# Dispatch rounds of a mixture-of-experts layer, each held until the round before has landed

### Which function is being tuned?

```python
scores = jax.nn.softmax(x2d @ wg_router.T, axis=-1)
topk_w, topk_idx = jax.lax.top_k(scores, TOP_K)                       # TOP_K = 6
topk_w = topk_w / (jnp.sum(topk_w, axis=-1, keepdims=True) + 1e-20)
...                                                                    # pos_in_e: rank of the token within its expert
C = CAP_FACTOR * (T * TOP_K // E)                                      # 384 rows for each of 32 experts
valid = pos_in_e < C
xe = jnp.zeros((E, C, D), x2d.dtype).at[flat_idx, safe_pos].add(x_rep)
g = jnp.einsum('ecd,edf->ecf', xe, w_gate)
u = jnp.einsum('ecd,edf->ecf', xe, w_up)
ye = jnp.einsum('ecf,efd->ecd', jax.nn.silu(g) * u, w_down)
y_tok = ye[flat_idx, safe_pos] * vmask
y = jnp.sum(y_tok.reshape(T, TOP_K, D) * topk_w[..., None], axis=1)
sh = jax.nn.silu(x2d @ ws_gate) * (x2d @ ws_up) @ ws_down
return y + sh
```

### Which lines change?

Ahead of rounds 2 to 5 GpSimd waits until the eight DMAs of the round before have landed.

```diff
                 for k in range(2):
                     dispatch(k)
                 for n in range(EXP1 + 2):
                     if n + 2 < TOP1:
+                        pool.wait_ge(dispatched[n + 1], 16 * TT)
                         dispatch(n + 2)
                     if n >= 2:
                         combine(n - 2)
```

### What did one profiled run look like?

The page is one execution under the profiler, slowest core; times in us unless marked ns, Lnnn a source line. Parts: engine busy times, 40 slices in busy tenths (PEclk is TensorE's granted clock), DMA queues, the critical chain, the costliest instruction groups (busy, mean ns, idle before and its releaser), DMA issues. The chain is left out here.

```text
span 1202.6 us, 17994 instructions
## 1 busy us (share of the span) xinstructions
PE 1063.7 (88%) x6224; PEld 891.4 (74%) x6224; DVE 748.0 (62%) x1249; ACT 624.1 (52%) x1020; POOL 628.8 (52%) x410
## 2 busy tenths in 40 slices
PE   4799999999999999999985899977868777999990
PEld 3688888888888888888864776644757677999990
DVE  5577764777547775577756644663886344777760
ACT  1466653666536665366642534424323244778870
POOL 2365623666236662366422267732323777878884
PEclk9999999999999999999997999987997887999996
DMA  4000000000001783000002236620200566788863
GB/s 164 1 19 10 18 1 2 18 10 18 1 2 35 174 213 106 1 1 1 1 1 73 92 130 207 223 70 10 92 1 15 194 205 197 196 218 214 204 126 46
DMA packets 46792, 99.57 MB, mean 83 GB/s; under 512 B 13073, under 2 KB 29014, under 8 KB 45040
## 3 DMA queue, kind: packets, MB, share of 16 engines
q1 hardware_dynamic: 30304, 84.02, 22.1%
q0 software_dynamic: 16400, 14.39, 6.7%
HBM read 83.88 MB, written 37.17 MB: 101 GB/s over the span
## 5 line engine op out<-in xcount | busy, mean ns | idle before, releaser
L400 POOL TENSOR_TENSOR at_prob<-at_prob,at_inv_sum 128x1024 f32<-128x1024 f32 x128 | 242.4, 1896 | 304.2 <-DVE at_inv_sum L622 304.2
L665 DVE TENSOR_TENSOR at_pt_l<-ps,at_pt_h 128x512 fp32r<-128x512 f32 x256 | 176.6, 690 | 109.9 <-ACT at_pt_h L589 109.5
L589 ACT ACTIVATE at_pt_h<-ps 128x512 fp32r<-128x512 f32 x256 | 152.7, 598 | 137.5 <-PE ps L510 137.1
L559 ACT ACTIVATE at_prob<-ps,at_neg_max 128x1024 f32<-128x1024 f32 x128 | 142.9, 1117 | 36.5 <-DVE at_neg_max L657 31.4
L657 DVE TENSOR_REDUCE at_neg_max<-ps 128x1 f32<-128x1024 f32 x128 | 155.6, 1216 | 3.6 <-PE ps L40 3.3
L510 PE MATMUL ps<-ident,at_prob 128*128 128x128 f32 x1024 | 153.5, 272 | 1.4 <-POOL at_prob L400 1.0
L510 PEld LDWEIGHTS ps<-ident,at_prob 128*128 128x128 f32 x1024 | 126.2, 139 | 36.3 <-POOL at_prob L400 3.5
L38 PE MATMUL ps<-at_k_h,at_q_h 128*128 128x512 f32 x256 | 120.7, 471 | 3.5 <-ACT at_prob L559 3.5
L38 PE MATMUL ps<-at_pt_h,at_v_h 128*128 128x512 f32 x256 | 103.5, 404 | 4.9 <-DVE at_pt_l L665 4.9
L40 PE MATMUL ps<-at_k_h,at_q_l 128*128 128x512 f32 x256 | 100.8, 394 | 0.0
L40 PE MATMUL ps<-at_pt_h,at_v_l 128*128 128x512 f32 x256 | 100.7, 393 | 0.0
(11 more groups left out here) (288 smaller groups left out, 2574.3 us busy)
## 6 DMA issues: line engine op xcount, KB each, us to landing
e_raw<-in_we SPq DMA_DIRECT2D x32, 624.0 KB, 5.7
f_cw_row<-cw SPq DMA_DIRECT2D x32, 512.0 KB, 4.3
slots<-in_empty SPq DMA_DIRECT2D x4, 3468.0 KB, 58.6
f_x_raw<-slots SPq DMA_DIRECT2D x32, 433.5 KB, 4.3
f_e_raw<-in_we SPq DMA_DIRECT2D x32, 128.0 KB, 2.9
at_wq_raw<-in_wq SPq DMA_DIRECT2D x4, 512.0 KB, 3.3
at_wo_raw<-in_wo SPq DMA_DIRECT2D x4, 512.0 KB, 3.3
x<-in_x SPq DMA_DIRECT2D x2, 512.0 KB, 4.5
```

The costliest lines, as they stand in the source:

```text
L400: nc.gpsimd.tensor_tensor(prob[:, t % RING, :], prob[:, t % RING, :], inv_sum[:, t:t + 1].broadcast_to([P, T]), ALU.mult).then_inc(normed, 1)
L559: nc.scalar.activation(halves(prob[:, t % RING, :]), slot(k), ACT.Exp, bias=neg_max[:, t:t + 1], accum_out=row_sum[:, t:t + 1]).then_inc(e ...
L589: nc.scalar.activation(pt_h[:, e[1] % 2, :], turned(e[1]), ACT.Copy).then_inc(pt_high, 1)
L665: nc.vector.tensor_tensor(pt_l[:, e[1] % 2, :], turned(e[1]), pt_h[:, e[1] % 2, :].bitcast(F32), ALU.subtract).then_inc(pt_split, 1)
```

### How long did it take before?

| | before |
|---|---|
| time, median of three | 1205.68 us |
| profiled execution, its own time | 1204.55 us |
| its span | 1202.6 us |
| TensorE / VectorE / ScalarE / GpSimd busy | 88% / 62% / 52% / 52% |

### What was expected?

The prediction took the dispatch rounds, GpSimd's back-to-back DMAs feeding TensorE, to set the pace from 940 to 1003 us. Three waits add 6.8 us, taken as 6.5: 1205.7 + 6.5 = 1212.2 us; predicted 1212, range 1207.5 to 1216.5.

### Faster or slower?

New time over old: 1.0077, so slower.

| | before | with the waits |
|---|---|---|
| time, median | 1206.15 us | 1215.39 us |
| ratio, 95% interval | | 1.0077 (1.0056 to 1.0098) |
| profiled execution, its own time | 1204.55 us | 1213.85 us |
| its span | 1202.6 us | 1212.0 us |

The ratio is of repeated runs of both on one chip, and compares undisturbed runs: one of the ten times of the kernel before was 2155.56 us and does not count. Times 1206.15 it is 9.3 us, with an interval of 6.8 to 11.8. It lies on the predicted side; the 6.5 us that were forecast are just under that interval.

A forecast was written before the change was run, and what follows sets the result against it.

The forecast's parts named there:

- the predicted side: Whole kernel: slower, 1212 us against 1205.7; chances within 1% 0.90, slower by over 1% 0.07, faster by over 1% 0.03.
- the 6.5 us that were forecast: Waits ahead of rounds 2 to 4: 6.5 us added, all on the path through the sixth expert.
- the core of the argument: Dispatch rounds, 940 to 1003 us: they set the pace; TensorE already idles 4.50 us for the sixth expert's rows.
- what the sixth expert loses is not won back: TensorE after the sixth expert: an expert is ready almost always, 48.97 of 50 us busy, so lost time stays lost.
- the fourth wait: Ahead of round 5: costs nothing; three adds intervene and round 5 starts over 7 us after round 4's last DMA.
- The sum: Waits ahead of rounds 2 to 4: landings of 2.7, 4.9, 3.0 us add 1.5, 3.6, 1.7, together 6.8; 6.5 taken.
- a shrinking second landing: Round 2's landing: its 4.9 us fell together with the tokens' store and may shrink once that round starts later; unsized.
- a wake-up of a few tenths at each wait: GpSimd at each wait: restarting costs a few tenths of a us, working against the shrinking landing.
- The way to the other side: Strongest counter-case: shortest landings (waits cost 3.4 us), TensorE's later waits spared, sixth expert at full clock; about 1204 us.
- The shifted adds: Counter-case, TensorE's later waits for reused row buffers: the moved adds spare it three of about 1 us.
- the sixth expert was to run at full clock: Counter-case, TensorE on the sixth expert: full clock instead of 0.50, saving some 2 us.

### Why was the prediction right, and by how much it was short?

**The main cause.** The change waits for a round's landing before it issues the next, three times with nothing else for GpSimd to do. Each time it sat idle 2.45, 3.58 and 2.52 us where 0.30 us had been, together 7.65 us more, all of it ahead of the sixth expert's rows, for which TensorE was idle already. The trace with the waits has that expert 7.50 us late, counted from the first scatter DMA (the first dispatch). The kernel became 9.3 us slower (95% interval 6.8 to 11.8), and 8.8 us in a second comparison (5.5 to 12.1).

**The lateness of the sixth expert's rows sets the loss.** This was the core of the argument, and the runs bear it out, whether the lateness came from landings or from useless work on GpSimd (fills: it sets a buffer that nothing reads any more to zero):

| kernel | sixth expert later by, us | time lost, us (interval) |
|---|---|---|
| wait ahead of round 5 alone | 0.4 | -0.8 (-3.6 to 1.9) |
| waits ahead of rounds 2, 3, 4 alone | 7.1 | 6.9 (3.9 to 9.9) |
| no waits, four useless fills ahead of round 5 | 6.9 | 4.3 (1.7 to 6.9) |
| the change | 7.5 | 9.3 (6.8 to 11.8) |
| the change, compared again | 8.3 | 8.8 (5.5 to 12.1) |
| no waits, eight useless fills ahead of round 5 | 15.6 | 16.9 (11.6 to 22.2) |
| the change and three more waits, in mid-round | 17.0 | 17.6 (12.1 to 23.3) |

The times lost are the ratios worked out on the median before. The lateness is of one trace each. The two kernels with fills leave the third to fifth experts unheld. With four fills the lateness of 6.9 us lies at the upper edge of a wide interval, so that comparison alone would decide nothing; with eight the loss of 16.9 us stands at the lateness of 15.6. So holding those experts is not what costs: TensorE waited for rows there anyway. Nor does the granted clock tell the kernels apart: up to the sixth expert's rows its mean is 0.83 before (940 to 1003 us) and 0.79 with the waits (943 to 1013 us), but 0.79 with four fills and no wait as well (943 to 1013 us, 265 matmuls).

**The steady stretch gives almost nothing back.** The prediction held that what the sixth expert loses is not won back, since TensorE is busy almost without a break from there on. The windows agree: 155.96 of 160 us before, 155.88 of 159 us after. The trace with the waits recovers 1 us (7.50 us late at the sixth expert, 6.5 at the final merge), and the traces show where it lies: in TensorE's later waits for the rows of an expert, 2.6 us before and 1.7 with the waits. Over all eight traces the way from the sixth expert to the merge is longer by about as much as these waits are:

| trace | TensorE's waits for rows behind the seventh expert, us | sixth expert to merge, us |
|---|---|---|
| the change, compared again | 0.5 | 182.2 |
| the change and three more waits | 0.7 | 183.4 |
| the change | 1.7 | 183.9 |
| before | 2.6 | 184.9 |
| eight fills ahead of round 5 | 3.0 | 185.2 |
| waits ahead of rounds 2, 3, 4 alone | 3.8 | 186.4 |
| wait ahead of round 5 alone | 4.2 | 186.2 |
| four fills ahead of round 5 | 4.8 | 186.5 |

The three traces with all four rounds held have the shortest waits. But the kernel with the waits ahead of rounds 2, 3 and 4 alone has 3.8 us of them, though it should behave like the changed kernel, in which the fourth wait is met before GpSimd comes to it. Whether the change shortens them or chance does is left open.

**The fourth wait is free.** It was said that three adds lie between rounds 4 and 5 and cover the landing. Alone it cost nothing that could be measured (ratio 0.9993, 0.9970 to 1.0016), with 8.19 us from the start of round 4's last DMA to round 5.

**The size of the waits: the term that was short.** The sum read each landing off the moment at which SyncE sent the next load: 1.5, 3.6 and 1.7 us, 6.8 together, and then took 6.5. From the idle times they were 2.15, 3.28 and 2.22 us, 7.65 together. The forecast had set a shrinking second landing against a wake-up of a few tenths at each wait, and let the first win without a size for either. Both came, and the trace with the waits gives both sizes. Read in the same way, off SyncE's loads, the three landings took 2.67, 3.80 and 2.75 us from the start of a round's last DMA, where 2.7, 4.9 and 3.0 had been read before; the second shrank by 1.1 us. On that reading alone the waits would add 5.4 us (9.22 less 3 x 1.28). But GpSimd began again 0.75, 0.76 and 0.75 us later than SyncE did after the same landing (3.42, 4.56 and 3.50 us after the start of the last DMA). These 2.3 us lead from 5.4 to the 7.65. So the wake-up is the term that was taken too small. That 6.5 came so close is in part luck: the landings were put 1.4 us too high (6.8 for 5.4), and the wake-up, 2.3 us, was given no place in the sum, so the two errors partly cancel.

The Trainium skill, page "DMA: Bandwidth & Descriptors", section "Anatomy of one DMA — SWDGE (gpsimd) path", says that the fixed cost of such a DMA, about 2 us, lies mostly in the completion: the semaphore is raised only once the last byte is confirmed in the target memory. The traces agree in kind: GpSimd is busy with one of these DMAs for 0.97 us and starts one each 1.28 us, while the quickest landing in the trace before came 2.3 us after its start, and the three that were waited for took 2.7, 3.8 and 2.7 us.

**What stays open.** The forecast loss of 6.5 us is just below the measured interval's low end. With 7.65 us the sum would lie inside it. Whether anything real remains of the 1.6 us (9.3 less 7.65) is not settled. The first dispatch of the two traces lay 2.7 us apart, but nothing shows that to be the change's: among eight traces it fell between 926.65 and 933.24 us, the earliest belongs to the kernel with the most waits, and the changed kernel itself had 930.11 us in one trace and 933.24 in another.

**The way to the other side did not come.** It asked for three things. Every landing was to take the shortest time seen, some 2.4 us, so that three waits cost 3.4 us; that is 1.1 us each, and the shortest wait added 2.15 us. The shifted adds were to spare TensorE its later waits for rows, some 3 us; they fell from 2.6 to 1.7 us in one trace of the changed kernel and to 0.5 in the other. And the sixth expert was to run at full clock; it did not, as turning its rows took 1.54 us in both traces, and the granted clock was 0.50 from 1005 to 1010 us before and from 1015 to 1020 us with the waits, each time after TensorE had sat idle for those rows.

### What carries over to other kernels?

A wait on a landing between DMAs that are independent of each other costs the landing and the restart, less the pitch: here 2.7 to 3.8 us and 0.75 us, less 1.28 us, so 2.2 to 3.3 us each. It counts in full where the issuing engine feeds the engine that sets the end. Put such a wait, if one is needed, behind other work of the same engine: the fourth one here, behind three adds, cost nothing that could be measured. To find the loss, follow the first consumer that still sits idle for the data (the sixth expert) rather than the waits: its lateness lay within the interval of the time lost, or at its edge, in all seven comparisons.

### What did the runs show of the hardware that was not expected?

- A landing waited for in mid-round, with only four DMAs of 128 rows issued since the last wait, still kept GpSimd idle 5.89 us once, against 2.35 to 3.31 us at that kernel's other five waits. SyncE had issued the store of the tokens to DRAM and the load of an expert's weights at that time (951.02 to 954.71 us), and the DMA share stood between 0.91 and 1.14 from 952 to 960 us. The longest wait of the changed kernel (3.58 us) came behind the same traffic: its landing took 3.8 us from 963.68 us on, with a DMA share of 1.00 to 1.09 from 958 to 964 us. That the traffic is the reason was not tested by itself.
- The same landing sets SyncE and GpSimd going at different times: GpSimd's next DMA started 0.75 to 0.76 us after SyncE's load at all three waits of the changed kernel.
- The part of the program ahead of the change varies between traces of identical instructions. In the windows from 625 to 635 us the granted clock was 1.00 and 1.00 in the trace before, and 0.89 and 0.77 in that of the changed kernel, and VectorE's first sum behind it started 3 us later (636.3 for 633.4 us). Of these 3 us some 1.4 were there ahead of the fall: TensorE's first matmul after an idle time of 1.50 us came at 627.44 us before and at 628.81 us in the changed kernel. Four of the eight traces show this fall of the clock, four do not; the kernel with three more waits does not. It is not the only source: with the four fills the first dispatch came at 930.16 us without it.
